# Node chain: six score banks split three and three, and one exponential per product

### Which function is being tuned?

```python
q = ew[c, 0] * (nodes[in_q] @ We[eq] + be[eq])
k = ew[c, 1] * (nodes[in_k] @ We[ek] + be[ek])
v = ew[c, 2] * (nodes[in_v] @ We[ev] + be[ev])
# _mha, 8 heads of 16 features, 512 queries by 512 keys
scores = jnp.einsum('bqhd,bkhd->bhqk', qh, kh) / jnp.sqrt(dh)
attn = jax.nn.softmax(scores, axis=-1)
ctx = jnp.einsum('bhqk,bkhd->bqhd', attn, vh).reshape(B, S, d)
nodes[c] = act_w[c] * (ctx @ wo) + q
```

### What was edited?

The six score banks become six single ones, three for each use, taken in turn by the running number of the product. A product for the maximum waits for the reduction of the product three before it (two before, until now). A product for the exponential waits for the exponential of the product three before it; until now every second one waited, for the double exponential two half steps earlier. Each exponential now reads one product, 128x512, where it read two, 128x1024, so ScalarE has 32 of them in a slot where it had 16; each product signals by itself. `PAIRS` is 32. The other hunks only carry the new count of events into the semaphores.

```diff
+SRING = 3
+PAIRS = MH * CH
...
-        s1_bank = [ps[:, n, :] for n in range(2)]
-        s2_bank = [ps[:, 2 + 2 * n:4 + 2 * n, :] for n in range(2)]
+        s1_bank = [ps[:, n, :] for n in range(SRING)]
+        s2_bank = [ps[:, SRING + n, :] for n in range(SRING)]
...
-                    ve.tensor_reduce(mx[s % 2][:, k // CH, k % CH:k % CH + 1], s1_bank[k % 2], AX.X, ALU.max).then_inc(max_done.sem, 1)
+                    ve.tensor_reduce(mx[s % 2][:, k // CH, k % CH:k % CH + 1], s1_bank[(PAIRS * s + k) % SRING], AX.X, ALU.max).then_inc(max_done.sem, 1)
...
             def exps(it, s, hs):
                 n = UNITS * s + hs // 2
-                ac.wait_ge(s2_done.sem, s2_done.at(it, s, hs))
-                if hs % 2 == 0:
-                    m = n - PRING
-                    ac.wait_ge(pv_done.sem, pv_done.at(it, m // UNITS, m % UNITS))
-                ac.activation(prob[n % PRING][:, 2 * (hs % 2):2 * (hs % 2) + 2, :], s2_bank[hs % 2], ACT.Exp).then_inc(exp_done.sem, 1)
+                for k in (2 * hs, 2 * hs + 1):
+                    ac.wait_ge(s2_done.sem, s2_done.at(it, s, k))
+                    if k % 4 == 0:
+                        m = n - PRING
+                        ac.wait_ge(pv_done.sem, pv_done.at(it, m // UNITS, m % UNITS))
+                    ac.activation(prob[n % PRING][:, k % 4, :], s2_bank[(PAIRS * s + k) % SRING], ACT.Exp).then_inc(exp_done.sem, 1)
...
-                m = s * MH * CH + k - 2
-                pe.wait_ge(max_done.sem, max_done.at(it, m // (MH * CH), m % (MH * CH)))
+                m = s * PAIRS + k - SRING
+                pe.wait_ge(max_done.sem, max_done.at(it, m // PAIRS, m % PAIRS))
...
-                    m = s * 2 * UNITS + hs - 2
-                    pe.wait_ge(exp_done.sem, exp_done.at(it, m // (2 * UNITS), m % (2 * UNITS)))
+                k = 2 * hs + half
+                if k % (4 * CH) == 0:
+                    pe.wait_ge(max_stacked[g].sem, max_stacked[g].at(it, s))
+                m = s * PAIRS + k - SRING
+                pe.wait_ge(exp_done.sem, exp_done.at(it, m // PAIRS, m % PAIRS))
...
-                pe.wait_ge(exp_done.sem, exp_done.at(it, s, 2 * u + 1))
+                pe.wait_ge(exp_done.sem, exp_done.at(it, s, 4 * u + 3))
```

More of the change, by code:

```diff
@@ L744, with __init__ @@
     AHEAD = 4
-    def __init__(self, sem, events, slots, by=1):
-        self.sem, self.events, self.slots, self.by = sem, events, slots, by
+    def __init__(self, sem, events, slots, by=1, ahead=AHEAD):
+        self.sem, self.events, self.slots, self.by, self.ahead = sem, events, slots, by, ahead
     def start(self, eng):
-        eng.sem_inc(self.sem, self.AHEAD * self.events * self.by)
+        eng.sem_inc(self.sem, self.ahead * self.events * self.by)
     def at(self, it, s, k=0):
-        return it * (self.slots * self.events * self.by) + ((s + self.AHEAD) * self.events + k + 1) * self.by
+        return it * (self.slots * self.events * self.by) + ((s + self.ahead) * self.events + k + 1) * self.by
 def chain_weights(nc, a, w):
@@ L886, in node_chain_phase, with count @@
         counts = []
-        def count(name, events, slots=SLOTS, by=1):
-            counts.append(Count(ctx.enter_context(nc.semaphore("b_" + name)), events, slots, by))
+        def count(name, events, slots=SLOTS, by=1, ahead=Count.AHEAD):
+            counts.append(Count(ctx.enter_context(nc.semaphore("b_" + name)), events, slots, by, ahead))
             return counts[-1]
@@ L943, in node_chain_phase @@
         UNITS = MG * CH
-        s2_done, exp_done, pv_done = count("s2_done", 2 * UNITS), count("exp_done", 2 * UNITS), count("pv_done", UNITS)
+        s2_done, exp_done, pv_done = count("s2_done", PAIRS), count("exp_done", PAIRS, ahead=2 * SLOTS), count("pv_done", UNITS)
         ctx_out, ctx_turned, den_inv, ctx_norm = (count(n, MG) for n in ("ctx_out", "ctx_turned", "den_inv", "ctx_norm"))
@@ L1077, in split @@
                 gp.wait_ge(done.sem, done.at(it, s, 2))
-                gp.wait_ge(s2_done.sem, s2_done.at(it, s - RING, 2 * UNITS - 1))
+                gp.wait_ge(s2_done.sem, s2_done.at(it, s - RING, PAIRS - 1))
                 gp.tensor_tensor(p[:, 1, :], whole[:], p[:, 0, :], ALU.subtract).then_inc(done.sem, 1)
@@ L1335, in scores_by_query @@
                     pe.wait_ge(q_stacked[s % 2].sem, q_stacked[s % 2].at(it, s // 2, MG * PARTS - 1))
-                m = s * MH * CH + k - 2
-                pe.wait_ge(max_done.sem, max_done.at(it, m // (MH * CH), m % (MH * CH)))
+                m = s * PAIRS + k - SRING
+                pe.wait_ge(max_done.sem, max_done.at(it, m // PAIRS, m % PAIRS))
                 c = k % CH
                 rows = slice(GROUP_ROWS * (h // 4), GROUP_ROWS * (h // 4) + SROWS)
-                pe.matmul(s1_bank[k % 2], qst[s % RING][rows, h % 4, c * P:(c + 1) * P].bitcast(FP32R),
+                pe.matmul(s1_bank[(PAIRS * s + k) % SRING], qst[s % RING][rows, h % 4, c * P:(c + 1) * P].bitcast(FP32R),
                           kst[s % RING][rows, h % 4, :].bitcast(FP32R), start=True, stop=True).then_inc(s1_done.sem, 1)
@@ L1346, in scores_by_key @@
                 g, c = u // CH, u % CH
-                if half == 0:
-                    if hs % (2 * CH) == 0:
-                        pe.wait_ge(max_stacked[g].sem, max_stacked[g].at(it, s))
-                    m = s * 2 * UNITS + hs - 2
-                    pe.wait_ge(exp_done.sem, exp_done.at(it, m // (2 * UNITS), m % (2 * UNITS)))
+                k = 2 * hs + half
[3 more added lines that the diff above has]
+                pe.wait_ge(exp_done.sem, exp_done.at(it, m // PAIRS, m % PAIRS))
                 j = 2 * (hs % 2) + half
                 rows = slice(GROUP_ROWS * g, GROUP_ROWS * g + SROWS + 2)
[L1354 to L1357, removed]
+                pe.matmul(s2_bank[(PAIRS * s + k) % SRING], kst[s % RING][rows, j, c * P:(c + 1) * P].bitcast(FP32R),
+                          qst[s % RING][rows, j, :].bitcast(FP32R), start=True, stop=True).then_inc(s2_done.sem, 1)
             def weigh_values(it, s, u):
                 g, c = u // CH, u % CH
-                pe.wait_ge(exp_done.sem, exp_done.at(it, s, 2 * u + 1))
+                pe.wait_ge(exp_done.sem, exp_done.at(it, s, 4 * u + 3))
                 if c == 0:
```

### Where does the old version spend its time?

How to read it: one execution, slowest core, us unless ns; L and a number is a source line. 1 busy time by engine, 2 the same in 40 slices (tenths; PEclk the granted TensorE clock), 3 DMA queues, 4 the chain that set the end, 5 groups by cost and what they waited for, 6 DMA issues and landing times.

```text
span 4263.9 us, 77772 instructions
## 1 busy us (share of the span) xinstructions
PE 3919.6 (92%) x25100; PEld 2043.9 (48%) x25100; DVE 3062.9 (72%) x6175; ACT 2672.2 (63%) x3330; POOL 1426.0 (33%) x1236
## 2 busy tenths in 40 slices
PE   5998988998983999999899999989999998999997
PEld 4777777777772333333333333333333333333333
DVE  4655555555543788888778888877888887888885
ACT  2444444444440477777667777766777776777775
POOL 2222222222213333334343333444333444333332
PEclk9999999999995799999889999989999998999998
DMA  1000000000003343334333433433334343333341
GB/s 26 8 15 8 8 15 8 15 8 8 15 4 68 49 59 61 58 58 69 61 60 56 62 61 58 68 63 57 57 59 62 61 67 63 58 57 59 57 61 31
DMA packets 159244, 191.60 MB, mean 45 GB/s; under 512 B 28384, under 2 KB 83296, under 8 KB 158832
## 3 DMA queue, kind: packets, MB, share of 16 engines
q1 hardware_dynamic: 150784, 184.52, 27.0%
q10 hardware_dynamic: 8048, 1.81, 0.2%
HBM read 23.66 MB, written 8.44 MB: 8 GB/s over the span
## 4 chain that ended last, share of the span: by engine, by line
PE 49%; DVE 8%; issue 7%; POOL 2%; ACT 1%; DMA 0%; SPq 0%; DVEq 0%; POOLq 0%; ACTq 0%
PE b_ps L1340 20%; PE b_ps L1371 14%; DVE b_mx L1155 5%; PE b_ps L1322 3%; PE b_ps L1415 2%; PE b_ps L1395 2%; PE b_ps L1409 2%; PE b_ps L1423 2%; DVE b_nm L1163 1%; ACT b_nrows L1265 1%; PE b_ps L1379 1%; PE b_ps L1354 1%; DVE b_hx L1138 0%; DVE b_stats L1125 0%; POOL b_hx L1096 0%
## 5 line engine op out<-in xcount | busy, mean ns | idle before, releaser
L1155 DVE TENSOR_REDUCE b_mx<-b_ps 128x1 f32<-128x512 f32 x3072 | 1975.9, 685 | 476.4 <-PE b_ps L1340 448.5
L1233 ACT ACTIVATE b_prob<-b_ps 128x1024 f32<-128x1024 f32 x1536 | 1572.8, 1024 | 647.6 <-PE b_ps L1354 594.9
L1340 PE MATMUL b_ps<-b_kst,b_qst 48*128 48x512 f32 x3072 | 1287.4, 477 | 96.1 <-DVE b_mx L1155 62.6
L1354 PE MATMUL b_ps<-b_qst,b_kst 50*128 50x512 f32 x3072 | 1271.4, 472 | 0.0
L1340 PEld LDWEIGHTS b_ps<-b_kst,b_qst 48*128 48x128 f32 x3072 | 532.2, 189 | 1143.2 <-DVE b_mx L1155 1016.3
L1371 PE MATMUL b_ps<-b_prob,b_vaug 128*32 128x512 f32 x6144 | 841.2, 620 | 0.6 <-ACT b_prob L1233 0.6
L1354 PEld LDWEIGHTS b_ps<-b_qst,b_kst 50*128 50x128 f32 x3072 | 526.2, 187 | 11.2 <-issue 8.1
L1072 POOL TENSOR_TENSOR b_qp<-b_qf,b_splitter 128x512 f32<-128x512 f32 x96 | 99.9, 1041 | 1256.4 <-ACT b_qf L1249 1256.4
L477 DVE TENSOR_TENSOR a_at<-a_ps,a_dec 128x512 f32<-128x512 f32 x256 | 176.4, 689 | 346.1 <-ACT a_dec L551 245.3
L547 ACT ACTIVATE a_absd<-a_ps 128x512 f32<-128x512 f32 x256 | 152.9, 597 | 412.1 <-PE a_ps L648 412.1
L657 PE MATMUL a_ps<-a_qm,a_phik 128*128 128x128 f32 x2048 | 291.9, 287 | 50.2 <-DVE a_at L477 33.9
(11 more groups left out here) (211 smaller groups left out, 5244.5 us busy)
## 6 DMA issues: line engine op xcount, KB each, us to landing
b_kst<-b_kp SPq DMA_DIRECT2D x576, 128.0 KB, 4.5
b_qst<-b_qp SPq DMA_DIRECT2D x576, 128.0 KB, 4.5
a_x<-in_x SPq DMA_DIRECT2D x16, 256.0 KB, 3.0
x_mid<-a_xn SPq DMA_DIRECT2D x16, 256.0 KB, 2.4
b_xi<-x_mid SPq DMA_DIRECT2D x16, 256.0 KB, 2.8
b_xo<-x_mid SPq DMA_DIRECT2D x16, 256.0 KB, 2.7
out<-b_hx SPq DMA_DIRECT2D x16, 256.0 KB, 2.6
a_modb<-mod_rows SPq DMA_DIRECT2D x16, 192.0 KB, 3.9
```

The costliest lines, as they stand in the source:

```text
L1155: ve.tensor_reduce(mx[s % 2][:, k // CH, k % CH:k % CH + 1], s1_bank[k % 2], AX.X, ALU.max).then_inc(max_done.sem, 1)
L1233: ac.activation(prob[n % PRING][:, 2 * (hs % 2):2 * (hs % 2) + 2, :], s2_bank[hs % 2], ACT.Exp).then_inc(exp_done.sem, 1)
L1340: pe.matmul(s1_bank[k % 2], qst[s % RING][rows, h % 4, c * P:(c + 1) * P].bitcast(FP32R), kst[s % RING][rows, h % 4, :].bitcast(FP32R), st ...
L1354: ins = pe.matmul(s2_bank[hs % 2][:, half, :], kst[s % RING][rows, j, c * P:(c + 1) * P].bitcast(FP32R), qst[s % RING][rows, j, :].bitcast ...
```

### How fast was the old version?

| what | value |
|---|---|
| median of 3 runs | 4263.52 us (4258.6 to 4269.97) |
| profiled execution | 4265.94 us, span 4263.9 us |
| granted TensorE clock, mean | 0.954 |
| busy share of the span | PE 92%, DVE 72%, ACT 63%, POOL 33% |
| stretch from 2000 to 4000 us | all node chain |

### What was predicted before the run?

The prediction took TensorE to set the pace, with VectorE close behind; 1.0 us a slot regained over 96 slots takes 96 us off 4263.5, giving 4168 us, range 4070 to 4280 us, with the exponential's added time absorbed.

### Faster or slower?

Run time went down by 3.4%.

The kernel after the change takes 4116.16 us (median, 4112.24 to 4128.24) against 4263.66 us before: 147.5 us less, a ratio of 0.9659 with a 95% interval of 0.9638 to 0.9679. The profiled execution spans 4126.4 us at a mean granted clock of 0.947 (before 4263.9 us at 0.954), so a faster TensorE clock is not the reason.

The account below looks back on a forecast made before the run.

Parts of the forecast that it names:

- The direction and the mechanism: Score products for the maximum: a third bank removes waits of TensorE and VectorE on both sides; faster by over 0.3%, chance 0.70.
- blocks of about a microsecond: TensorE weighing values or using the shared bank while VectorE runs dry; two reductions cover 1.37 us, three 2.05 us.
- The size: Whole kernel: 1.0 us a slot comes back, times 96 slots, 96 us off 4263.5 us.
- the quarter: VectorE's idle time before score products: about a quarter of its 4.3 us a slot comes back, 1.0 us.
- the count of four: The same 1.0 us a slot, expressed as four waits of 0.26 us.
- The price of the exponential: ScalarE: 32 exponentials of 598 ns for 16 of 1024 ns, 2.75 us more a slot, absorbed mostly off the path.
- The feared way to the other side: TensorE waits for exponentials pushed late by ScalarE's copies: 1.4 us a slot, 4395 us; slower by over 0.3%, chance 0.20.

### Why was the prediction right?

**The main cause** is the third bank for the score products that go to the maximum. With that bank taken away again, and all else of the change kept, the kernel took 4294.99 us, 1.0063 of the kernel before, against 4116.16 us and 0.9659 with it. The bank is worth 4%, about 175 us, and the rest of the change gives back 28 us of that. What the bank takes away is a wait of TensorE: before the change, six times in each ordinary slot (one away from the borders between groups of 24), a score product stood still until VectorE had done a reduction, and what stood behind it came later too. An ordinary slot fell from 27.93 to 26.32 us.

**The direction and the mechanism held.** The forecast said that TensorE sets the pace but stands still where a product waits for the reduction two before it, and that a third bank lets both engines run through each other's blocks. A slot has 16 half steps of two pairs of score products each. In an ordinary slot of the kernel before, six of the 16 second pairs started 0.39 to 0.60 us after the first; after the change all 16 start after 0.33 or 0.34 us. Cutting each reduction from 685 to 418 ns in the old kernel, by taking each maximum over half of the keys, brought the ordinary slot from 27.93 to 26.28 us, where the third bank brought it to 26.32 us; both together gave 26.28 us again. Two unlike ways of removing the wait for a reduction end at the same figure, which is what TensorE's own sequence takes. With a 27.70 us busy TensorE in a slot of 27.93 us before and 26.21 in 26.32 us after, its busy share could not have told this: it was 99% both times, since a product that starts alone is recorded as 0.50 us and one right behind another as 0.39 us.

On such waits the Trainium skill, Perfetto Trace Analysis, section Optimization Strategy, says that the same gap repeating on the engine that should be saturated can mean that there are too few buffers in SBUF or PSUM for the next tile. This case's trace agrees: one more PSUM bank in the ring took 1.61 us out of each ordinary slot, though the gap stood in longer steps between products and hardly in TensorE's idle time.

One detail of the mechanism was off. The forecast set the third bank against blocks of about a microsecond, in which VectorE runs dry. TensorE's waits stood elsewhere: three of the six behind short blocks of transposes of about 0.6 us, where two reductions take longer than TensorE's half step, and three where VectorE had other work between two reductions.

**The size was too small.** The forecast took 1.0 us a slot, a quarter of VectorE's 4.3 us of waits for products, expressed as four waits of TensorE of 0.26 us: 96 us in all. An ordinary slot lost 1.61 us and the kernel 147.5 us. No row stood behind the quarter or behind the count of four. That the waits at the second pairs came to 1.0 us (six, of 0.06 to 0.27 us), and that VectorE's waits also fell by 1.0 us, from 4.3 to 3.3 us a slot, is in part luck: VectorE isn't the engine that sets the pace, and its idle time was the wrong measure. The term that was left out is what stood behind a late pair: it started later as well, so that the values' product followed after 0.43 us (2402.63 to 2403.06 us), where it follows a pair that didn't wait after 0.33 us (2403.74 to 2404.07 us). These steps give 0.55 us a slot more. The range, 4070 to 4280 us, also took in no change at all (4263.66 us).

**The price of the exponential was far too high.** The forecast took 32 instructions of 598 ns for 16 of 1024 ns, 2.75 us a slot more for ScalarE. Its busy time in an ordinary slot went from 21.64 to 21.98 us, 0.34 us more. The exponentials alone went from 16.39 to 17.3 us, 0.9 us more, a third of the forecast; the engine as a whole gained less than that because they now overlap more with its other instructions. The mean duration of one, 595 ns, is as forecast, but neighbours overlap: two of them take 1.08 us from the start of the first to the end of the second, where one double took 1.02 us.

```profile
2399.44 1.03 ACT L1233 ACTIVATE b_prob<-b_ps 128x1024 f32<-128x1024 f32 x1
2401.17 1.02 ACT L1233 ACTIVATE b_prob<-b_ps 128x1024 f32<-128x1024 f32 x1 [0.69 <-PE b_ps L1354]
```

These are ScalarE's timeline before the change, and this after:

```profile
2400.69 1.08 ACT L1236 ACTIVATE b_prob<-b_ps 128x512 f32<-128x512 f32 x2 [0.19 <-PE b_ps L1357]
```

The Trainium skill, Perfetto Trace Analysis, section Optimizing Scalar/DVE Operations, gives about 51 ns of overhead for a ScalarE instruction on PSUM and says that the profiled latency shows about twice the overhead, since half of it overlaps with the next instruction. The trace agrees: 0.06 us for one instruction more, and 0.9 us for the 16 more of a slot.

**The feared way to the other side did not come**, that ScalarE's other copies push the ring of exponentials late and TensorE pays 1.4 us a slot. In the whole trace after, TensorE's products for the exponential waited 2.0 us for an exponential, and their weight loads 12.1 us. The weight loads of the values' products did wait more for one, 59.4 us against 7.1 us between 2000 and 4000 us, but that did not lengthen the slot: with the reductions cut short, single and double exponentials both give 26.28 us. With the maximum on two banks, three and four banks for the exponential gave 4294.99 and 4291.9 us, so a fourth bank brought nothing and ScalarE had time to spare. The single exponential costs 25 to 28 us there, and the way it does so was not forecast: the last section has what the trace shows of it.

**What stays open.** A kernel with three banks for the maximum and double exponentials over the other three was not run, so it isn't shown that the exponential had to be split to spare the bank. Nor is it shown what holds the four slots at each border between groups of 24, which take 35 to 39 us in the kernel after and 35 to 42 us in the kernel before.

### What carries over to other kernels?

Where an engine takes its instructions in order and a ring of buffers couples it to another, size the ring by the places where the other engine falls behind, not by the mean load. VectorE had 23.3 us of work in a slot of 27.9 us, and still two banks were too few in six of 16 half steps: where TensorE's half step was 1.25 us and two reductions took 1.29 us, and where VectorE did 0.67 to 0.76 us of other work between two reductions. A third bank lets VectorE fall behind by one reduction more, 0.68 us, and was worth 4%.

Price such a change by the distance between the pacing engine's present slot and its sequence without waits, which steps without a wait in the same timeline give; count what stands behind a late step too, and do not go by how long the other engine idles. And price the splitting of an instruction by what the engine's busy time gains when neighbours run back to back, not by the mean duration of one.

### What did the runs show of the hardware that was not expected?

A wait of its own may cost a product its place beside its partner. The two products of a pair, one for a maximum and one for an exponential, use different rows of the array, and in 97.7% of the pairs of the kernel after they start within 0.05 us of each other. With single exponentials and the maximum on two banks, the second product of every pair has a wait where only every second one had, and the timeline shows it starting later when its partner has just waited for a reduction:

```profile
2403.53 0.18 PEld L1344 LDWEIGHTS b_ps<-b_kst,b_qst 48*128 48x128 f32 x1 [0.26 <-DVE b_mx L1158]
2403.54 0.50 PE L1344 MATMUL b_ps<-b_kst,b_qst 48*128 48x512 f32 x1
2403.61 0.18 PEld L1358 LDWEIGHTS b_ps<-b_qst,b_kst 50*128 50x128 f32 x1
2403.62 0.49 PE L1358 MATMUL b_ps<-b_qst,b_kst 50*128 50x512 f32 x1
```

Counted over the timeline from 2000 to 4000 us, 18.6% of these products start more than 0.05 us behind their partner in that kernel, against 3.5% in the kernel before and 2.3% after the change. An estimate from these: 15% more of 32 pairs at 0.08 us is 0.4 us a slot, as large as the 0.37 us by which its ordinary slot is longer than before (28.30 against 27.93 us). The trace has a comparison of its own: from 3700 to 4180 us, in the last group of 24, none of 541 pairs of the same kernel starts so far apart, and its ordinary slot there takes 27.90 us, as in the kernel before. So the lag and the longer slot come and go together, and a single exponential with its wait doesn't bring them by itself; what sets them off in the earlier groups is open, and no run changed the lag alone. With the third bank the lag is as rare as before; and with halved maxima, where hardly a product waits for one, slots with single and with double exponentials both take 26.28 us.
